# A bias addition and a reciprocal at other places of a software pipeline

**Profile.** One profiled execution on the slowest core, in us unless ns is written; L12 is line 12 of the kernel. 1 busy time (PEld: TensorE's weight loads), 2 busy tenths in 40 slices (PEclk: granted clock), 3 DMA queues, 4 the chain that ended last, 5 costly groups with the idle time before them and its releaser, 6 DMA issues.

```text
span 606.4 us, 15242 instructions
## 1 busy us (share of the span) xinstructions
PE 549.7 (91%) x5469; PEld 448.0 (74%) x5469; DVE 425.1 (70%) x716; ACT 367.9 (61%) x670; POOL 362.8 (60%) x451
## 2 busy tenths in 40 slices
PE   4448898899999999999999997887999999999997
PEld 4136676676776677677667765567899999999997
DVE  7665888898998989899898977433456655554531
ACT  5313477888788787888878788585333343343331
POOL 3444553666557566655756663254877777777764
PEclk9775799999999999999999999899999999999999
DMA  8300001221222122112211111121000000000011
GB/s 271 131 0 1 19 21 55 74 73 57 62 69 74 54 71 72 55 58 67 73 53 55 56 57 57 36 75 54 20 18 22 32 17 17 35 17 17 17 36 36
DMA packets 34893, 31.54 MB, mean 52 GB/s; under 512 B 7266, under 2 KB 33522, under 8 KB 34852
## 3 DMA queue, kind: packets, MB, share of 16 engines
q1 hardware_dynamic: 34852, 30.99, 16.0%
HBM read 17.61 MB, written 12.85 MB: 50 GB/s over the span
## 4 chain that ended last, share of the span: by engine, by line
PE 58%; DVE 16%; issue 10%; POOL 6%; ACT 4%; DMA 3%; SPq 2%; DVEq 1%; ACTq 0%; POOLq 0%
PE mb L1003 27%; PE s L1003 21%; DVE nmax L823 7%; PE po L1003 6%; DMA sums<-oT 2%; PE mb L1092 2%; DVE xh L923 1%; DVE rot L834 1%; ACT prob L567 1%; PE mb L1102 1%; POOL qk L452 1%; DMA prob<-in_ada 1%; PE mb L1218 1%; DVE bn L911 1%; POOL tok L488 1%
## 5 line engine op out<-in xcount | busy, mean ns | idle before, releaser
L823 DVE TENSOR_REDUCE nmax<-s 128x4 f32<-128x1024 f32 x128 | 155.8, 1217 | 16.7 <-PE s L1003 15.9
L567 ACT ACTIVATE prob<-s 128x1024 f32<-128x1024 f32 x128 | 132.1, 1032 | 32.2 <-PE s L1003 31.5
L1003 PE MATMUL s<-stk 64*128 64x256 f32 x1024 | 110.0, 319 | 11.0 <-ACT prob L567 4.4
L1003 PEld LDWEIGHTS s<-stk 64*128 64x128 f32 x1024 | 74.7, 190 | 41.5 <-issue 16.8
L1003 PE MATMUL s<-hT,tok 128*128 128x256 f32 x768 | 104.0, 285 | 1.4 <-ACT qk L645 1.4
L1003 PE MATMUL mb<-w,stk 128*128 128x256 f32 x768 | 100.5, 280 | 0.0
L1003 PEld LDWEIGHTS s<-hT,tok 128*128 128x128 f32 x768 | 96.4, 190 | 2.5 <-ACT qk L645 1.6
L1003 PEld LDWEIGHTS mb<-w,stk 128*128 128x128 f32 x768 | 95.1, 188 | 0.2 <-POOL stk L530 0.2
L590 ACT CAST stk<-mb 128x512 fp32r<-128x512 f32 x128 | 70.3, 590 | 22.6 <-PE mb L1092 21.6
L1003 PE MATMUL mb<-wqkv,hT 128*128 128x512 f32 (+1 forms) x384 | 81.1, 354 | 0.1
L1003 PE MATMUL po<-prob,val 128*32 128x256 f32 x1024 | 69.4, 389 | 1.8 <-ACT oT L579 1.8
(11 more groups left out here) (135 smaller groups left out, 837.5 us busy)
## 6 DMA issues: line engine op xcount, KB each, us to landing
mixed<-oT SPq DMA_DIRECT2D x32, 256.0 KB, 2.2
X<-in_x SPq DMA_DIRECT2D x16, 256.0 KB, 2.8
on<-mixed SPq DMA_DIRECT2D x32, 128.0 KB
rbc<-rsums SPq DMA_DIRECT2D x32, 128.0 KB
out<-rot SPq DMA_DIRECT2D x16, 256.0 KB, 2.1
prob<-in_ada SPq DMA_DIRECT2D x2, 512.0 KB, 5.5
oT<-in_w SPq DMA_DIRECT2D x1, 1024.0 KB, 9.2
w_raw<-in_w SPq DMA_DIRECT2D x1, 1024.0 KB, 7.3
```

The lines of the kernel that those rows point to most:

```text
L567: nc.scalar.activation(prob[:, (p // 2) % 2, 2 * (p % 2):2 * (p % 2) + 2].rearrange("p j t n -> p (j t n)"), s2[:].rearrange("p j t n -> p ...
L823: v.tensor_reduce(dst[:, 8 * u:8 * u + 2, :, i:i + 1], s1[:], AX.X, ALU.max, negate=True).then_inc(maxed, 1)
L1003: return nc.tensor.matmul(o, lhs, rhs, start=start, stop=stop, skip_group_check=True)
```

**Old kernel.**

| what | before |
|---|---|
| median of 3 runs | 608.37 us (608.09 to 610.34) |
| profiled execution | 608.18 us, span 606.4 us |
| PE (TensorE) busy | 549.7 us, 91% |
| DVE (VectorE) busy | 425.1 us, 70% |
| ACT (ScalarE) busy | 367.9 us, 61% |
| POOL (GpSimd) busy | 362.8 us, 60% |
| DVE waiting for the sums' DMA before the reciprocal | 11.4 us in 14 waits |
| DVE waiting for TensorE before the V copy (L901) | 19.7 us in 15 waits |
| share of the chain that ended last: PE, DVE, issue, POOL | 58%, 16%, 10%, 6% |

**Reference program.**

```python
x = rmsnorm(x) * (1 + scale(c)) + shift(c)
h = layer_norm(x) * (1 + scale1) + shift1
q, k, v = split(h @ wq + bq), split(h @ wk + bk), split(h @ wv + bv)
q, k = rotary(q), rotary(k)
attn = softmax(q @ k.T / sqrt(16))
x = x + (attn @ v) @ wo + bo          # the bias bo is the addition that moves
h = layer_norm(x) * (1 + scale2) + shift2
return x + gelu(h @ ff_w1 + ff_b1) @ ff_w2 + ff_b2
```

**Patch.** On GpSimd, the addition of the output bias to X, a 128 x 512 operation, stood at the end of iteration b and took batch f = b+2. It now stands near the head of the iteration, behind the reciprocal root of the RMS norm and ahead of the lower half of hT, and takes batch b. It is the same addition, two iterations later for each batch; the residual that needs it comes in iteration b+2.

On VectorE, `invert(b - 1)`, the reciprocal of the softmax sums, moves from behind the maxima of pair 2 to behind those of pair 4. In the DMA queue, the store of the reciprocals moves behind the copy of the maxima of the next batch, and the load that spreads them out moves behind the store of the first half of the attention output.

```diff
 # DMA queue, iteration(b)
                 get_mixed(b - 1, 1 - par, 1)
-                put_rsum(b - 1, 1 - par)
-                get_rsum(b - 1, 1 - par)
                 if live(b + 1):
                     wait(sp, mrow_ready, 2 * b + 3)
                     maxima_to_stacks(1 - par, 0)
+                put_rsum(b - 1, 1 - par)
                 put_mixed(b, par, 0)
+                get_rsum(b - 1, 1 - par)
 # GpSimd, iteration(b)
                 inverse_rms()
+                if live(b):
+                    if isinstance(b, int) and b == 0:
+                        pool.wait_ge(bias_ready, 1)
+                    wait(pool, xh_ready, b + 1)
+                    x1 = X[:, bass.ds(b * NT, NT), :]
+                    g.tensor_tensor(x1, x1, bias_sb[:, 0:1, :].to_broadcast([P, NT, D]), ALU.add).then_inc(bo_added, 1)
                 if live(f):
 
                     wait(pool, h_hi, f + 1)
                     g.tensor_tensor(hT[:, par, 1], hf[:], hT[:, par, 0].bitcast(F32), ALU.subtract).then_inc(hT_ready, 1)
...
                     g.tensor_tensor(rstd[:], var2[:], neg_half[:], ALU.pow).then_inc(rstd_ready, 1)
-                add_bo()
 # VectorE, iteration(b)
                 maxima(s, 2)
-                invert(b - 1)
...
                 maxima(s, 4)
+                invert(b - 1)
                 if live(s):
                     wait(dve, v_done, s + 1)
```

More of the change, by code:

```diff
@@ L430, in iteration @@
                     g.tensor_tensor(hT[:, par, 1], hf[:], hT[:, par, 0].bitcast(F32), ALU.subtract).then_inc(hT_ready, 1)
[L431 to L438, removed]
                 if last(b + 1):
```

**Estimate beforehand.** Two close limits: VectorE paces the 21.30 us iteration in turn, TensorE is busy for 20.64. Up to 1.7 us VectorE slack per batch, counted as 0.65 us on about 15 batches, 10 us, gives 598.5 us, range 591 to 605.5.

**Effect.** Run time went down by 0.68%.

The changed kernel took 604.61 us (median of 6 runs, 603.91 to 605.92), the kernel before 608.93 us in the same runs (608.09 to 610.34): a ratio of 0.9932, with a 95% interval from 0.9915 to 0.9949. The gain is 4.3 us where 10 were forecast.

The account below looks back on a forecast made before the run.

Parts of the forecast that it names:

- the two savings: On VectorE: 0.96 us from the normalisation, and the reciprocal's 0.73 us wait and 0.35 us work; up to 1.7 us per batch.
- credited with 0.96 us: VectorE's normalisation: GpSimd's bias addition starting beside it was said to stretch its second instruction, losing 0.96 us per batch.
- a saving on VectorE pays until TensorE is full: Steady loop: VectorE's savings, up to 1.7 us per batch, were to count against TensorE's 0.66 us idle plus stretched score groups.
- The chain of waits: Steady loop, 21.30 us: V projection, VectorE's normalisation and residual, stacks, store and landing of the sums, rotary products; VectorE paces.
- The term of 0.65 us per batch: Steady loop: gain of 0.65 us counted on about 15 batches, 10 us in all.
- The later reciprocal cost nothing: Reciprocal ends about 6 us later, near 297, put done by some 304; the scaling needing it stands at 310.9.
- The new place of the bias addition: About 282.4 to 283.7, beside a maximum and the residual; small GpSimd operations moving up may cost back 0.3 us.
- The forecast of a slower kernel through a reordered DMA queue: About 614 us if the moved addition held up VectorE's path by 1.29 us and the queue delayed the maxima; slower 0.04.

**Why the direction was right and the size was not.**

The measured 604.61 us lies at the slow end of the range that was given, 591 to 605.5, and the kernel did get faster; but of the two savings that were to bring this about only one did.

**The main cause of the gain is one line on VectorE.** With the reciprocal moved behind the maxima of pair 4 and nothing else changed, the kernel took 605.23 us against 609.29, and its steady iteration 20.86 us in place of 21.23, the same as with the whole change (20.85). Before, VectorE stood in front of the reciprocal of the softmax sums until these had landed, 0.73 us in each iteration, and the rotary products, GpSimd's sums and the stacks for TensorE came behind it. Two pairs of heads later the sums have long landed and VectorE has nothing else to do there.

**The bias addition was credited with 0.96 us and is worth nothing.** The prediction saw rightly that the addition on GpSimd held up the normalisation on VectorE: with the addition elsewhere its pair of instructions took 0.73 us in place of 1.69. It took the second one to be held up; it was the first, which took 1.36 us, and the second followed it with 0.40. The Trainium skill, in "SBUF — State Buffer", section "SBUF: two separate sides", describes a port pair that VectorE and GpSimd share as an exclusive lock: for VectorE in a two-port mode, or with two SBUF inputs against a GpSimd instruction that reads SBUF, whichever starts first has the pair for its whole instruction. By that, the VectorE instruction would come through only when GpSimd's ends, and the trace agrees: the addition ran from 281.10 to 282.38, and the VectorE instruction that began at 281.17 ended at 282.53. Which mode VectorE's instruction ran in, no row shows. But with the bias addition moved and nothing else changed the kernel took 608.83 us beside 608.67 for the kernel before, 21.23 us per iteration in both, and VectorE waited 0.51 and 0.41 us for TensorE right behind the normalisation. (Read at the maxima of pair 0 instead of the residual, the ten iterations are 0.3 us shorter in this kernel, so the addition's move is worth 0.03 us per iteration at most.) The step that failed is "a saving on VectorE pays until TensorE is full": it added two savings on the same engine into one amount of slack. They lie on two different ways. The normalisation is followed by a residual that waits for the output projection, which stands late in TensorE's own order; what is saved ahead of it ends there. Only the reciprocal and its wait for the sums lay on the way that closed the loop.

**The chain of waits was read too widely.** The prediction took the iteration to be paced by VectorE, along a chain through the normalisation, the residual and the stacks (the operands of the score matmuls) into the sums and the rotary products. The chain did list these instructions, but with the normalisation 0.96 us shorter the waits for TensorE came in its place, 0.51 and 0.41 us: another way ended nearly as late, and the chain shows one way only. That the normalisation's delay cost nothing was shown only by removing it alone.

**The term of 0.65 us per batch was mis-sized; it measured 0.37.** It was set against TensorE's idle time, 0.66 us in the iteration. That idle time was not what the change could win: over ten iterations TensorE is idle 5.8 us before and 6.8 us after, while its busy time for the same matmuls shrank by 4.7 us. With the reciprocal moved alone it is idle 5.1 us; with the bias addition moved alone 7.5 us, and nothing is gained. Busy time holds waits too: weight loads for the scores waited 6.0 us for VectorE's maxima before and 1.7 us after. What the moved reciprocal took off its path is 0.73 us of wait and 0.35 us of work, 1.08 us; of that 0.57 us came back at once as a wait for a product of TensorE's, and the next step started 0.46 us earlier. The iteration gained 0.37 us. With two products of 0.68 us taken out of VectorE as well the iteration stayed at 20.86 us, so the limit it then meets is not VectorE's. What it is stays open. TensorE's own order of work is the nearest suspect, busy for 203.5 of 208.58 us with the reciprocal moved alone. Waits for the exponentials on ScalarE are not needed for it: in the changed kernel TensorE and its weight loads wait for them 3.2 and 4.9 us in ten iterations, but so they do with the bias addition moved alone (3.2 and 5.1), where nothing is gained, and with the reciprocal moved alone, at the same 20.86 us, only some 0.3 us.

**A loss that the prediction did not see: the clock in the last two iterations.** The changed kernel's profile was 6.3 us ahead before them and 3.5 us after them. In these two iterations the granted clock was at 0.50, the 1.2 GHz level, for about 6.8 and 3.4 us; in the profile before for 3.4 us. With filler matmuls where TensorE waited, the clock stayed at 1.00, the 2.4 GHz level, both kernels needed exactly 42.18 us for these iterations, and the times were 602.30 with the change and 608.22 without, 5.9 us apart, though these medians scatter too much to show the difference by themselves. So the lower clock cost 3.7 us in the profile of the changed kernel and 0.9 us in the one before. The Trainium skill, in "TensorE: Matmul & The Clock Gate", section "What's actually happening", says that the clock follows how busy TensorE has recently been. The trace agrees as to the sign: in the changed kernel TensorE had waited 0.57 and 1.42 us and was 0.6 us short of the end of a wait of 1.18 us when the clock first fell, and with those waits filled there was no fall. Why nearly the same waits led to 3.4 us at the lower clock in one profile and to 6.8 in another stays open. What the rows do show is that the fall came at another point of the same work: behind the start of the matmuls that followed the third wait, by 0.4 and 0.9 us, in the two profiles with 3.4 us, and earlier, within the second or the third wait, in the four with 6.8. Six profiles without filler had one short piece, one long piece, or a long and a short one, and only the two that contain both halves of the change had the last; two are too few to blame the change for it. The lengths are known for these profiles alone.

**What held.** The later reciprocal cost nothing: the scaling of the attention output that needs it never waited for it in the steady loop. The new place of the bias addition held up nothing that lengthened the iteration. The forecast of a slower kernel through a reordered DMA queue did not come about either; with the old order the iteration is the same to 0.01 us.

**The sum.** Forecast were 0.65 us on 15 batches, 10 us. In the profiles the changed kernel was 0.9 us ahead when iteration 0 began (at the maxima of pair 0, 72.45 against 73.35 us), gained 5.4 us more by the end of iteration 12, nothing in iteration 13, which took 20.1 us in both, and gave 2.8 us back in the last two. That makes the 3.5 us at the end of the attention loop, beside 4.3 us between the medians. The start cannot be counted as the change's: in the profiles with filler, which have the same instructions up to there, the changed kernel began iteration 0 another 1.2 us earlier and the kernel before 2.2 us later. So the loop's own gain is the 3.75 us of the ten iterations and what the iterations beside them add; that the medians lie 4.3 us apart in spite of the clock's loss is not accounted for to the last microsecond.

**What to carry to other kernels.**

When several engines are nearly full, savings on one engine do not add: for each, follow the instruction to the next one that waits for another engine, and count only what gets past that wait. An instruction that waits for a DMA in front of work that others need is worth moving; idle time of the busiest engine is no measure of what can be won, since its busy rows hold waits too. And where a loop runs out and TensorE starts to wait, look at its granted clock before comparing ends of kernels: compare a steady stretch between two recurring instructions first.

**What the runs showed of the hardware.**

- A GpSimd instruction of 1.28 us, started 0.07 us ahead of it, stretched a VectorE instruction on SBUF operands from 0.41 to 1.36 us; it ended 0.15 us behind GpSimd's. Of the 20 such instructions between 150 and 350 us in the kernel before, the shortest took 0.40 us and the longest 1.37.
- In the last two attention iterations, amid three waits of TensorE of 0.56 to 1.43 us close together, the granted clock fell to 0.50 in all six profiles without filler, for 3.4 or about 6.8 us at a time. There the V projection of 12 matmuls took from 2.20 to 2.91 us in place of 1.66.
- 49 filler matmuls in TensorE's waiting time, with nobody reading their results, kept the clock at 1.00 and shortened these iterations by 0.9 and 3.7 us.
